# Attention masks of the second pair of key heads: written into the banks by VectorE instead of multiplied in by TensorE

## The chip, the cores and the metric

The kernel runs on one core of a Trainium2 chip. The metric is the device time of one launch in microseconds (us). The program is written engine by engine: each engine has its own list of instructions in a fixed order, and the engines wait for each other only through semaphores.

## The reference, cut to what matters

The input is 8 sequences of 256 tokens with 128 features. The first layer adds a two-way state-space block and a mixture of experts; it takes the first three quarters of the time and isn't touched. The second layer adds a routed expert block and two attention blocks one after the other, first a causal one (global), then one with a window of 32 tokens (local). Only the attention is touched:

```
scores = einsum('bhqd,bhkd->bhqk', q, k) / sqrt(8)
scores = where(mask, scores, -1e30)        # 16 heads, 4 key heads, head width 8, 256 tokens
probs  = softmax(scores);  out = einsum('bhqk,bhkd->bhqd', probs, v)
# global: mask = (query >= key);   local: 0 <= query - key < 32
```

## The kernel before, in words

**Tiling.** A "sequence" `b` runs from 0 to 15: 0 to 7 are the eight sequences under the causal mask, 8 to 15 the same ones under the window. Each sequence has three blocks of 128 keys by 128 queries, in the order of `BLOCKS` (L237): two diagonal ones and one of earlier keys with later queries. Each block is done as two units, the even unit for key heads 0 and 1 and the odd unit for key heads 2 and 3. Unit `U` therefore has `b = U // 6`, and there are 96 units. Key head `kv` owns PSUM bank `kv`, so odd units always use banks 2 and 3.

**One unit.** TensorE's `scores(U)` (L1886) first waits until ScalarE has read the bank pair two units earlier (`probs_ready`, `U - 1`). On a diagonal block it then writes the mask (0 or -30000) into both banks, one product of an identity with the broadcast mask per bank (L1902, 512 columns), and adds the two score products on top (L1910). For the window, the block of earlier keys is only a corner of 32 keys by 32 queries, masked by L1899 and multiplied by L1907; under the causal mask that block needs no mask. ScalarE's `exps(U)` takes the exponential of both banks into `probs` (L995). `average(t)` (L1933, L1930) multiplies the probabilities of both units of a block with the values; four such products carry `av_done`, and ScalarE copies the result out (L1002).

**The order.** `attention_timeline()` (L188) writes the order of everything around the units by hand. Time is counted in slots, one per unit, and the pattern repeats every 12 slots (two sequences, a "group" `G`, of which there are 8). Within a slot TensorE does what is due first and the unit last; the readers (VectorE, ScalarE) take turned queries and keys first, then the unit, then the rest. In a group, by slot:
- slots 0, 3, 4, 6, 9, 10: `turn`, the transposition of keys or queries on TensorE (L1828, L1834) into bank 7 and VectorE's copy out of it (`copy_turned`: L1433 for keys, L1435 for queries);
- slots 1, 5, 7, 11: `back`, the transposition of the attention's result on TensorE (L1941), also through bank 7, and VectorE's division `head_out` (L1465, L1468);
- the preparation of the next group, through bank 6: T at slot 10 (L1770, copied by ScalarE's L905), L at 0, Q at 1 (TensorE L1776, VectorE L1367, L1369), K at 3 (L1774, then L914, L1376, L1378, L1384), then the norms `sqr` at 4 (L920, L1389), `inv` at 5 (L926, L1396), `split` at 6 (ScalarE L931, L933, VectorE L1400, L1402);
- slot 7: the root mean square of the group after the next one, `rms`: ScalarE L902, VectorE L1309 and L1311 (`rms_sums`), GpSimd's power L590, then VectorE's L1317 (`rms_scale`), which waits for it. Groups 0 to 5 have one;
- slots 7 and 9: the output product of the group before, O1 (L1770, ScalarE L937) and O2 (TensorE L1776, VectorE's L1406 and, under the window, L1410).

The loops that walk this order are `for ev in AT_ORDER` on TensorE and `for ev in AT_READERS` on VectorE and ScalarE. VectorE skips the units.

Of the kernel before, what the change touches and what calls it, by code (L numbers as in the profile page):

```python
# [23 lines left out]
P = 128  # L24
D = 128
SEQS, SEQ = 8, 256
# [13 lines left out]
GROUP = HEADS // KV  # L40
LAT = 32
WINDOW = 32
# [50 lines left out]
    "m_sum", "m_mean", "m_sq", "m_step", "m_pow", "m_done", "q_sq", "q_var", "q_pow", "q_done", "early_exp",  # L93
    "rms_sq", "rms_sum", "rms_var", "rms_pow", "rms_done", "prep_ready", "prep_free",
    "rope_a", "roped", "v_ready", "qk_sq", "qk_sum", "qk_var", "qk_ln", "qk_inv", "qk_normed", "qk_hi", "qk_split",
    "turn_q", "turn_copied", "scores_ready", "probs_ready", "av_done", "den_done",
    "ones_ready", "av_copied", "out_ready",
]

# [137 lines left out]
BLOCKS = ((0, 0), (1, 1), (0, 1))  # L237
UNITS1 = 2 * SEQS * len(BLOCKS) * KV // 2
# [6 lines left out]
FILL_AT = {e: LATER[2 * (e - 1):2 * e if e < EXPERTS - 1 else None] for e in range(1, EXPERTS)}  # L245
TURN = {ev: n for n, ev in enumerate(ev for ev in FILL + AT_ORDER if ev[0] in ("turn", "back"))}
PREP = {ev: n for n, ev in enumerate(ev for ev in FILL + AT_ORDER if ev[0] in ("T", "L", "Q", "K", "O1", "O2"))}


def shared_before(q):  # L250
# [44 lines left out]
def build(nc, a, out):  # L295
    with ExitStack() as ctx:
        def sb(name, shape, dt=F32):
            return ctx.enter_context(nc.sbuf_tensor(name, shape, dt))

        sem = {name: ctx.enter_context(nc.semaphore(name)) for name in SIGNALS}  # L300

        ps = ctx.enter_context(nc.psum_tensor("ps", [P, 8, 512], F32))
# [82 lines left out]
        masks = sb("masks", [P, 3, P], F16)  # L385
# [66 lines left out]
        def after(eng, name, count):  # L452

            if not (isinstance(count, int) and count <= 0):
                eng.wait_ge(sem[name], count)
# [81 lines left out]
        def _(pool):  # L537
# [71 lines left out]
            for ev in MAIN_READERS:  # L609
# [38 lines left out]
                elif ev[0] == "dt":  # L648
                    _, g, half = ev
                    n = HALVES * g + half  # L650
                    pool.wait_ge(sem["side_free"], SIDE[ev] + 1)
                    pool.wait_ge(sem["u_ready"], g + 1)
                    after(pool, "drive_ready", drives_before(STATES * HALVES * max(g - 1, 0)))
                    if g > 1:
                        pool.wait_ge(sem["side_ready"], SIDE["t", g - 2] + 1)
                    pool.tensor_tensor(dtu[:, g % 2, half], dt[:, g % 2, half], u_s[:, g % 2, half], ALU.mult) \
                        .then_inc(sem["dtu_ready"], 1)
                    if n == 0:
                        pool.wait_ge(sem["dtu_ready"], 1)
                        pool.wait_ge(sem["e0_down"], PAIRS0)  # L660
                        drive_half(0, 0)
                elif ev[0] == "down" and ev[1] % 2:
                    b = ev[1] // 2
                    pool.wait_ge(sem["ln0_var"], b + 1)
                    pool.tensor_tensor(seqstat[:, b % 2, 3], seqstat[:, b % 2, 2], halfc[:, 0:2], ALU.pow) \  # L665
                        .then_inc(sem["ln0_pow"], 1)
# [14 lines left out]
        def _(act):  # L681
# [72 lines left out]
            def copy_y(ev):  # L754
                _, g, half = ev
                act.wait_ge(sem["e0_added"], PAIRS0)
                act.wait_ge(sem["side_ready"], SIDE[ev] + 1)
                if g:
                    act.wait_ge(sem["side_ready"], SIDE["finish", g - 1] + 1)
                act.activation(yT[:, half], side, ACT.Copy).then_inc(sem["side_free"], 1)  # L760
# [128 lines left out]
            def prepare(ev):  # L889
# [5 lines left out]
                if kind == "rms":  # L895
                    if l:
                        act.wait_ge(sem["prep_free"], PREP["O2", k] + 1)
                    elif k < 3:
# [4 lines left out]
                elif kind == "T":  # L903
                    act.wait_ge(sem["prep_ready"], PREP[ev] + 1)
                    act.activation(xmT[:, cols_k], ps[:, PREP_BANK], ACT.Copy, scale=cols[:, 2 + l:3 + l]) \  # L905
                        .then_inc(sem["prep_free"], 1)
                elif kind == "L":
                    act.wait_ge(sem["prep_ready"], PREP[ev] + 1)
                    act.activation(latT[:, cols_k], ps[0:LAT, PREP_BANK], ACT.Copy).then_inc(sem["prep_free"], 1)
                elif kind == "K":  # L910
                    act.wait_ge(sem["prep_ready"], PREP[ev] + 1)
                    act.wait_ge(sem["ones_ready"], 2)
# [22 lines left out]
                elif kind == "O1":  # L935
                    act.wait_ge(sem["prep_ready"], PREP[ev] + 1)
                    act.activation(xmT[:, cols_k], ps[:, PREP_BANK], ACT.Copy).then_inc(sem["prep_free"], 1)  # L937
# [76 lines left out]
        def _(dve):  # L1014
# [336 lines left out]
            def prepare(ev):  # L1351
# [11 lines left out]
                elif kind == "Q":  # L1363
                    dve.wait_ge(sem["prep_ready"], PREP[ev] + 1)
                    after(dve, "roped", G)
# [62 lines left out]
            def copy_turned(b, part):  # L1428

                dve.wait_ge(sem["turn_q"], TURN["turn", b, part] + 1)  # L1430
                if part == 0:
                    after(dve, "scores_ready", 6 * (b - 1))
                    ins = dve.tensor_copy(kT[:, b % 2], ps[:, TURN_BANK, 0:SEQ])  # L1433
                else:
                    ins = dve.tensor_copy(qT[:, b % 2, :, (part - 1) * P:part * P],  # L1435
                                          ps[:, TURN_BANK].rearrange("p (j n) -> p j n", n=P))
                ins.then_inc(sem["turn_copied"], 1)
# [21 lines left out]
            def head_out(n):  # L1459

                o = ps[:, BACK_BANK].rearrange("p (j g d) -> p g j d", j=GROUP, g=KV)
                dve.wait_ge(sem["turn_q"], TURN["back", n] + 1)
                if n >= 2:
                    dve.wait_ge(sem["turn_copied"], TURN["back", n - 2] + 1)
                dve.reciprocal(den[:, n % 2].rearrange("p (g j) -> p g j", g=KV), o[:, :, :, HD]) \  # L1465
                    .then_inc(sem["den_done"], 1)
                dve.wait_ge(sem["den_done"], n + 1)
                dve.tensor_tensor(heads[:, n % TILES].rearrange("p (g j d) -> p g j d", g=KV, j=GROUP),  # L1468
                                  o[:, :, :, 0:HD],
                                  den[:, n % 2].rearrange("p (g j) -> p g j", g=KV).unsqueeze(3)  # L1470
                                  .broadcast_to([P, KV, GROUP, HD]), ALU.mult).then_inc(sem["turn_copied"], 1)

            for ev in AT_READERS:
                if ev[0] == "turn":
                    copy_turned(ev[1], ev[2])
                elif ev[0] == "back":
                    head_out(ev[1])
                elif ev[0] not in ("unit", "average", "copy"):
                    prepare(ev)
# [3 lines left out]
        def _(pe):  # L1483
# [393 lines left out]
            for k in range(4):  # L1877
                pe.wait_ge(sem["e_turned"], k + 1)
                after(pe, "e_added", k - 1)
                for t in range(4):  # L1880
                    for s in range(2):
                        last = pe.matmul(ps[:, 4 + k % 2, t * D:(t + 1) * D], slotT[:, s, 4 * k + t], eo[:, 2 * k + t // 2, s],
                                         start=(s == 0), stop=(s == 1))
                last.then_inc(sem["e_comb"], 1)

            def scores(U):  # L1886

                b, t = U // 6, U // 2
                kt, qt = BLOCKS[t % 3]
                l, r = b // SEQS, b % 2  # L1890
                kvs = (2 * (U % 2), 2 * (U % 2) + 1)
                corner = l and kt != qt
                if t % 3 < 2:
                    pe.wait_ge(sem["turn_copied"], TURN["turn", b, 1 + t % 3] + 1)
                after(pe, "probs_ready", U - 1)
                near = slice(P - WINDOW, P)
                for kv in kvs:
                    if corner:
                        pe.matmul(ps[near, kv, 0:GROUP * WINDOW], ident16[:, near],  # L1899
                                  masks[:, 2, 0:WINDOW].unsqueeze(1).broadcast_to([P, GROUP, WINDOW]), start=True, stop=False)  # L1900
                    elif kt == qt:
                        pe.matmul(ps[:, kv], ident16[:], masks[:, l].unsqueeze(1).broadcast_to([P, GROUP, P]),  # L1902
                                  start=True, stop=False)
                for kv in kvs:
                    g = slice(32 * kv, 32 * kv + 32)
                    if corner:
                        last = pe.matmul(ps[near, kv, 0:GROUP * WINDOW], kT[g, r, near], qT[g, r, :, P:P + WINDOW],  # L1907
                                         start=False, stop=True)
                    else:
                        last = pe.matmul(ps[:, kv], kT[g, r, kt * P:(kt + 1) * P], qT[g, r, :, qt * P:(qt + 1) * P],  # L1910
                                         start=(kt != qt), stop=True)
                last.then_inc(sem["scores_ready"], 1)

            def average(t):
# [129 lines left out]
```

## Time and profile before

| what | us |
|---|---|
| median of 3 runs | 864.99 (861.15 to 867.09) |
| the profiled execution, its own time | 863.02 |
| its span, from the first to the last instruction | 860.2 |

The page of the profile gives, besides the span, the busy time of each engine, the span in 40 slices with the granted TensorE clock, the chain of work that ended last, and the costliest groups of instructions by line. "PEld" is TensorE's weight load, which runs beside its products. Rows of consecutive products overlap in the profile; how long TensorE is really held by a group is read from the start of one group to the start of the next, or from the chain, whose pieces don't overlap.

### The profile page before, as it was taken

The page shows a single profiled execution, that of the slowest core. Times are in us where ns is not written, and L with a number is a line of the kernel's source. Part 1 is how long each engine was busy: PE and PEld are TensorE (multiplying, and loading weights), DVE is VectorE, ACT ScalarE, POOL GpSimd, SP SyncE. Part 2 cuts the span into 40 slices and gives each one's busy share as a digit, 9 for nine tenths or more (in the row PEclk, how much of TensorE's full clock was granted, in tenths as well). Part 3 has the DMA queues.
Part 4 walks back from the last instruction along what each step waited for, and adds up shares of the span by engine and source line. Part 5 has one row for each costly group of instructions (what it writes and reads, how often), then busy time and mean ns, then how long its engine had stood idle before and what let it go on. Part 6 is the DMA issues. An engine that isn't in the chain of part 4 may idle for free.

```text
span 860.2 us, 13124 instructions
## 1 busy us (share of the span) xinstructions
PE 693.0 (81%) x4243; PEld 480.8 (56%) x4243; DVE 584.4 (68%) x851; ACT 591.6 (69%) x1220; POOL 415.3 (48%) x362
## 2 busy tenths in 40 slices
PE   5798959697886978879768766688897898898886
PEld 5586936365664665656646645576683333333433
DVE  6343669897997988969778879886325445545542
ACT  3443448888988888888787886854635667766663
POOL 4300039798796987969878779860000000000000
PEclk8898979789899898988978977979998999999999
DMA  3222435465464453635635447700200000000000
GB/s 108 99 79 76 153 97 193 140 168 169 123 191 133 158 169 123 190 130 152 183 96 151 154 123 204 255 12 1 74 26 1 1 1 1 1 1 1 13 14 24
DMA packets 48130, 85.78 MB, mean 100 GB/s; under 512 B 6320, under 2 KB 11448, under 8 KB 48064
## 3 DMA queue, kind: packets, MB, share of 16 engines
q1 hardware_dynamic: 48064, 84.96, 32.5%
q8 instruction: 34, 0.56, 0.3%
q14 instruction: 32, 0.26, 0.1%
HBM read 83.37 MB, written 1.57 MB: 99 GB/s over the span
## 4 chain that ended last, share of the span: by engine, by line
PE 35%; ACT 24%; issue 14%; DVE 10%; POOL 2%; DVEq 0%; POOLq 0%; ACTq 0%
ACT scaled L791 6%; ACT ps L775 5%; PE ps L1643 5%; PE ps L1933 3%; PE ps L1592 3%; ACT decay_sb L775 3%; PE ps L1623 3%; PE ps L1902 2%; PE ps L1910 2%; DVE moe L1088 2%; DVE ps L1088 2%; PE ps L1596 2%; PE ps L1637 2%; PE ps L1941 2%; DVE hc L1096 1%
## 5 line engine op out<-in xcount | busy, mean ns | idle before, releaser
L577 POOL TENSOR_TENSOR drive<-dtu,b_sb 128x512 f32<-128x512 f32 x160 | 202.8, 1275 | 1.2 <-DMA b_sb<-bc_rows 0.5
L585 POOL TENSOR_TENSOR hc<-moe,c_sb 128x512 f32<-128x512 f32 x128 | 162.9, 1273 | 44.0 <-DVE moe L1088 43.9
L1088 DVE TENSOR_TENSOR_SCAN moe<-ps,drive 128x512 f32<-128x512 f32 x128 | 153.2, 1197 | 0.0
L1643 PEld LDWEIGHTS ps<-ident,hc 128*128 128x128 f32 x1024 | 133.1, 156 | 32.6 <-issue 26.4
L1643 PE MATMUL ps<-ident,hc 128*128 128x128 f32 x1024 | 150.3, 299 | 0.0
L1088 DVE TENSOR_TENSOR_SCAN ps<-decay_sb,ps 128x512 f32<-128x512 f32 x96 | 117.4, 1223 | 37.6 <-PE ps L1623 22.1
L995 ACT ACTIVATE probs<-ps 128x1024 f32<-128x1024 f32 (+1 forms) x96 | 87.9, 916 | 77.2 <-PE ps L1910 67.0
L1623 PE MATMUL ps<-ident,scaled 128*128 128x128 f32 x384 | 66.9, 302 | 67.8 <-ACT scaled L791 65.5
L791 ACT ACTIVATE scaled<-dtuT,bT 128x128 f32<-128x128 f32 x384 | 121.4, 388 | 0.0
L775 ACT ACTIVATE ps<-dt,negA 128x510 f32<-128x510 f32 x160 | 105.9, 676 | 2.2 <-DVE ps L1100 1.7
L590 POOL TENSOR_TENSOR stat<-stat,halfc 128x4 f32<-128x4 f32 x7 | 7.0, 1006 | 202.7 <-DVE stat L1311 202.7
L1623 PEld LDWEIGHTS ps<-ident,scaled 128*128 128x128 f32 x384 | 48.2, 154 | 81.7 <-ACT scaled L791 80.5
L1096 DVE TENSOR_TENSOR hc<-ps,c_sb 128x512 f32<-128x512 f32 x128 | 84.9, 664 | 0.0
L775 ACT ACTIVATE decay_sb<-dt,negA 128x510 f32<-128x510 f32 x96 | 68.2, 710 | 0.0
L1088 DVE TENSOR_TENSOR_SCAN ps<-ps,drive 128x512 f32<-128x512 f32 x32 | 39.2, 1224 | 22.6 <-ACT ps L775 20.3
L1933 PE MATMUL ps<-probs,v_ring 128*32 128x512 f32 x320 | 45.9, 648 | 0.0
L665 POOL TENSOR_TENSOR seqstat<-seqstat,halfc 128x2 f32<-128x2 f32 x8 | 5.6, 696 | 75.8 <-DVE seqstat L1235 75.8
L1902 PE MATMUL ps<-masks,ident 128*128 128x512 f16 x128 | 41.1, 405 | 0.0
L708 ACT ACTIVATE hT<-ps,wbuf 128x256 f32<-128x256 f32 x64 | 25.9, 472 | 19.5 <-PE ps L1694 19.4
L1941 PE MATMUL ps<-ident,avT 128*128 128x128 f32 x128 | 21.1, 289 | 17.4 <-DVE qT L1435 15.9
L1592 PE MATMUL ps<-u_s,w_x 128*104 128x512 f32 x32 | 28.2, 1037 | 7.2 <-DVE acc L1136 4.3
L1709 PEld LDWEIGHTS ps<-wbuf,hT 128*128 128x128 f32 x256 | 31.0, 193 | 3.1 <-issue 2.6
(264 smaller groups left out, 1207.1 us busy)
## 6 DMA issues: line engine op xcount, KB each, us to landing
b_sb<-bc_rows SPq DMA_DIRECT2D x128, 256.0 KB, 3.3
c_sb<-bc_rows SPq DMA_DIRECT2D x128, 256.0 KB, 3.4
wbuf<-in_pack SPq DMA_DIRECT2D x16, 514.0 KB, 3.4
wbuf<-in_pack SPq DMA_DIRECT2D x8, 512.0 KB, 4.1
x_sb<-in_x SPq DMA_DIRECT2D x4, 256.0 KB, 3.6
out<-x_sb SPq DMA_DIRECT2D x4, 256.0 KB, 2.3
w_in<-in_w_in SPq DMA_DIRECT2D x1, 512.0 KB
bc_rows<-bcx SPq DMA_DIRECT2D x8, 64.0 KB, 2.9
```

The costliest lines, as they stand in the source:

```text
L577: pool.tensor_tensor(drive_of(N, half), dtu[:, N // STATES % 2, half], b_sb[:, N % B_RING], ALU.mult) \
L585: pool.tensor_tensor(hc[:, 2 * (N % DEEP) + half], h_of(q), c_sb[:, N % C_RING], ALU.mult).then_inc(sem["hc_pooled"], 1)
L775: act.activation(seqs(decay_bank(q))[:, :, lo:lo + SEQ - 1], seqs(dt[:, g % 2, half])[:, :, lo:lo + SEQ - 1], ACT.Exp, scale=negA[:, g // ...
L791: last = act.activation(scaled[:, n % 2, block], dtuT[:, block], ACT.Copy, scale=bT[:, t, j:j + 1])
L995: act.activation(probs[keys, t % 3, heads_u, 0:width], ps[keys, heads_u, 0:width], ACT.Exp, scale=HD ** -0.5).then_inc(sem["probs_ready"], 1)
L1088: dve.tensor_tensor_scan(h_of(q)[:, turn], decay_bank(q)[:, turn], source[:, turn], 0.0, ALU.mult, ALU.add).then_inc(sem["scan_done"], 1)
L1096: dve.tensor_tensor(hc[:, 2 * (N % DEEP)], h_of(q), c_sb[:, N % C_RING], ALU.mult).then_inc(sem["hc_ready"], 1)
L1592: last = pe.matmul(ps[0:XROWS, SIDE_BANK], w_x[:, dr, h2], u_s[:, g % 2, h2], start=(h2 == 0), stop=(h2 == HALVES - 1))
L1623: last = pe.transpose(ps[:, H_BANKS[N % OWN_H], block], scaled[:, n % 2, block], ident[:])
L1643: last = pe.matmul(ps[:, Y_BANK + half, block], hc[:, 2 * (N % DEEP) + half, block], ident[:], start=False, stop=True, is_transpose=True, ...
L1902: pe.matmul(ps[:, kv], ident16[:], masks[:, l].unsqueeze(1).broadcast_to([P, GROUP, P]), start=True, stop=False)
L1933: last = pe.matmul(ps[g, AV_BANK + qt], v, probs[:, t % 3, kv], start=(t % 3 < 2), stop=(t % 3 != 1))
```

## The change

Odd units from 3 on that have a mask, so both diagonal blocks of every sequence and under the window also the corner, no longer get it from TensorE. VectorE writes it into banks 2 and 3 with one copy for both (128 x 1024 elements, or 32 x 256 for a corner), and TensorE's first score product adds to what is there. VectorE waits for the same event as TensorE did (`probs_ready`, `U - 1`), and its copy stands in its order ahead of the even unit before, in slot `U - 1`, behind a turned copy of that slot and behind everything of the slots before. TensorE waits for it in `scores(U)` on a new semaphore, `bank_masked`. Those are 31 diagonal units (15 under the causal mask, 16 under the window) and 8 corners. Even units and unit 1 stay as they were.

```diff
+def masked_by_vector(U):
+    b, (kt, qt) = U // 6, BLOCKS[U // 2 % len(BLOCKS)]
+    return 1 < U < UNITS1 and U % 2 == 1 and (kt == qt or b >= SEQS)
+
+MASKED_UNITS = [U for U in range(UNITS1) if masked_by_vector(U)]
...
+            def mask_banks(U):
+                b, (kt, qt) = U // 6, BLOCKS[U // 2 % len(BLOCKS)]
+                l = b // SEQS
+                dve.wait_ge(sem["probs_ready"], U - 1)
+                if kt == qt:
+                    ins = dve.tensor_copy(ps[:, 2:4].rearrange("p v (j q) -> p (v j) q", q=P),
+                                          masks[:, l].unsqueeze(1).broadcast_to([P, 2 * GROUP, P]))
+                else:
+                    near = slice(P - WINDOW, P)
+                    ins = dve.tensor_copy(ps[near, 2:4, 0:GROUP * WINDOW].rearrange("p v (j q) -> p v j q", q=WINDOW),
+                                          masks[near, 2, 0:WINDOW].unsqueeze(1).unsqueeze(1).broadcast_to([WINDOW, 2, GROUP, WINDOW]))
+                ins.then_inc(sem["bank_masked"], 1)
+
             for ev in AT_READERS:
+                if ev[0] == "unit" and masked_by_vector(ev[1] + 1):
+                    mask_banks(ev[1] + 1)
...
+                seeded = masked_by_vector(U)
+                if seeded:
+                    pe.wait_ge(sem["bank_masked"], MASKED_UNITS.index(U) + 1)
...
-                for kv in kvs:
+                for kv in () if seeded else kvs:
                     if corner:
                         pe.matmul(ps[near, kv, 0:GROUP * WINDOW], ident16[:, near],
...
-                                         start=(kt != qt), stop=True)
+                                         start=(kt != qt), stop=True, skip_group_check=seeded)
```

## Rows read from the trace of the kernel before

**Rows 1.** The page, busy time of the engines over the span
```profile
PE 693.0 (81%) x4243; PEld 480.8 (56%) x4243; DVE 584.4 (68%) x851; ACT 591.6 (69%) x1220; POOL 415.3 (48%) x362
```
**Rows 2.** The attention's stretch: us, busy by engine, PEclk, DMA share, GB/s
```profile
647.10:859.00 211.90, 178.58 (x1253) 77.27 (x1252) 103.70 (x211) 132.45 (x193) 6.04 (x6) 0.95 0.02 5
```
**Rows 3.** Who waited for whom from 640 us on: total, times, longest
```profile
PE ps L1941 <- DVE qT L1435: 15.9, 12, 2.5
...
DVE xm L1317 <- POOL stat L590: 6.7, 6, 1.1
```
**Rows 4.** Slots 7 to 10 of group 1 in order of time
```profile
697.08 0.59 PE L1902 MATMUL ps<-masks,ident 128*128 128x512 f16 x2
697.60 0.39 PE L1910 MATMUL ps<-qT,kT 32*128 32x512 f16 x2
697.79 0.69 DVE L1317 TENSOR_TENSOR xm<-xn,stat 128x512 f32<-128x512 f32 x1 [1.12 <-POOL stat L590]
698.40 0.42 DVE L1433 CAST kT<-ps 128x256 f16<-128x256 f32 x1
698.73 0.68 DVE L1406 TENSOR_TENSOR acc<-xn,ps 128x512 f32<-128x512 f32 x1
...
699.46 0.66 PE L1770 MATMUL ps<-ident,xm 128*128 128x128 f32 x4
700.05 0.39 PE L1910 MATMUL ps<-qT,kT 32*128 32x512 f16 x2
```
**Rows 5.** The chain that ended last, 700 to 730 us: start, length, what
```profile
702.34 0.33 PE ps L1834 x4
...
707.27 0.43 PE ps L1902 x2
707.70 0.32 PE ps L1910 x2
708.02 0.99 PE ps L1933 x8
...
716.04 0.54 PE ps L1910 x2
716.58 1.86 PE ps L1933 x8
```
**Rows 6.** Slots 5 to 7 of group 4, TensorE in order of time
```profile
792.17 0.63 PE L1941 MATMUL ps<-ident,avT 128*128 128x128 f32 x4 [1.73 <-DVE qT L1435]
792.73 0.28 PE L1899 MATMUL ps<-masks,ident 128*32 128x128 f16 x2
792.95 0.23 PE L1907 MATMUL ps<-qT,kT 32*32 32x128 f16 x2
```
**Rows 7.** Groups of VectorE by line and form, whole span
```profile
L1400 DVE TENSOR_TENSOR qs<-qk,qs 128x1024 f16<-128x1024 f32 x8 | 9.8, 1225 | 16.8 <-ACT ks L933 16.8
L1433 DVE CAST kT<-ps 128x256 f16<-128x256 f32 x16 | 6.7, 422 | 11.6 <-PE ps L1828 11.6
L1281 DVE CAST mask<-route 128x96 f16<-128x96 f32 x1 | 0.2, 209 | 0.0
```
**Rows 8.** Units 1 to 3 of group 7 in order of time
```profile
834.39 1.02 ACT L995 ACTIVATE probs<-ps 128x1024 f32<-128x1024 f32 x1 [0.48 <-PE ps L1910]
...
836.14 0.39 PE L1910 MATMUL ps<-qT,kT 32*128 32x512 f16 x2
```
**Rows 9.** The last of six stretches at half clock, and one after a like wait; columns as rows 2
```profile
818.30:821.80 3.50, 3.50 (x20) 1.48 (x13) 1.61 (x3) 1.18 (x3) 0.00 (x0) 0.51 0.00 0
...
791.00:795.00 4.00, 2.83 (x24) 1.21 (x24) 3.29 (x8) 2.11 (x5) 0.00 (x0) 1.00 0.00 0
```
**Rows 10.** TensorE after three waits in order of time: the longest, one more, one before unit 9
```profile
664.18 0.63 PE L1941 MATMUL ps<-ident,avT 128*128 128x128 f32 x4 [2.55 <-DVE qT L1435]
...
741.47 0.63 PE L1941 MATMUL ps<-ident,avT 128*128 128x128 f32 x4 [1.78 <-DVE qT L1435]
...
775.76 0.27 PE L1828 MATMUL ps<-ident,ks 128*128 128x128 f16 x2 [1.56 <-DVE moe L1468]
```

More of the change, by code:

```diff
@@ L95 @@
     "rope_a", "roped", "v_ready", "qk_sq", "qk_sum", "qk_var", "qk_ln", "qk_inv", "qk_normed", "qk_hi", "qk_split",
-    "turn_q", "turn_copied", "scores_ready", "probs_ready", "av_done", "den_done",
+    "turn_q", "turn_copied", "bank_masked", "scores_ready", "probs_ready", "av_done", "den_done",
     "ones_ready", "av_copied", "out_ready",
@@ L1907, in scores @@
                         last = pe.matmul(ps[near, kv, 0:GROUP * WINDOW], kT[g, r, near], qT[g, r, :, P:P + WINDOW],
-                                         start=False, stop=True)
+                                         start=False, stop=True, skip_group_check=seeded)
                     else:
                         last = pe.matmul(ps[:, kv], kT[g, r, kt * P:(kt + 1) * P], qT[g, r, :, qt * P:(qt + 1) * P],
-                                         start=(kt != qt), stop=True)
+                                         start=(kt != qt), stop=True, skip_group_check=seeded)
                 last.then_inc(sem["scores_ready"], 1)
```

## The prediction

> **What bounds the kernel now.** I read the page first. TensorE is busy for 81% of the span and no other engine for more than 69% [rows 1], but that is an average over very different stages, so I went to the stretch in which the edited code runs. The units start at 648 us and the last one is over at about 851 us. In that stretch TensorE is busy for 178.6 of 211.9 us, VectorE for 103.7, ScalarE for 132.5 [rows 2]: TensorE is the busiest engine, and VectorE looks half empty. Next I read who waits for whom [rows 3]. TensorE waits 12 times, 15.9 us in all, for VectorE's copy of turned queries, once 2.5 us. So the stretch is TensorE's own list, broken by places where a chain over VectorE, ScalarE and GpSimd ends last. Everything here is in order on each engine, so the question is for each unit: is VectorE's copy done when TensorE gets there?
>
> One place is special. In slot 7 of groups 0 to 5 VectorE sums squares, waits for GpSimd's power (six waits, the longest 1.1 us [rows 3]) and scales (L1317). In group 1 that scaling runs from 697.79 to 698.48, and TensorE's mask products of unit 9 start at 697.08, its score products at 697.60 [rows 4]. TensorE is thus 0.9 us ahead of VectorE there, and needs nothing of it.
>
> **What goes.** On the chain a pair of diagonal mask products holds TensorE for 0.43 us (707.27 to 707.70) [rows 5]. A pair of corner masks holds it for 0.22 us, from 792.73 to the score products at 792.95 [rows 6]. With 31 pairs and 8 corners TensorE loses 31 x 0.43 + 8 x 0.22 = 15.1 us of work. That is the most that can be gained directly; what is really gained depends on where VectorE's copy ends.
>
> **What the copy costs.** No row of before writes a mask from VectorE. The nearest is the cast out of PSUM: 256 elements take 422 ns; L1400, with 1024 elements, takes 1225 ns [rows 7]. Between them lie 1.05 ns an element and 0.15 us for the rest. From above the bound is therefore 1.22 us. From below: L1281 casts 96 elements from SBUF to SBUF in 209 ns, where those two would give 254 ns; two elements per 1.05 ns would give 204 ns; at that rate 1024 elements take 0.69 us, which would shorten each of the six stalls below by 0.53 us and with the smaller waits save some 4 us. I take 1.22 us, since the destination is PSUM as the source is in the nearest row, and 0.42 us for a corner (256 elements). The Trainium skill (VectorE: DVE Perf Modes, "Why PSUM operands drop a tier") says the same for 4-byte data: any operand in PSUM takes the two-port mode away, and an fp32 one leaves the base rate. By that page the slow end holds, and the sum is the one below; were the fast end true, the sum would be about 4 us less.
>
> **Unit 9, groups 0 to 5: a new stall.** VectorE's mask for unit 9 stands in slot 8, so behind everything of slot 7, and L1317 is the last of it. Call its end E (698.48 in group 1). The mask runs from just before E (successive VectorE operations overlap by 0.08 us) to E + 1.14, and with 0.12 us for the signal the score products start at E + 1.26, so at 699.74 and not 697.60. From there on TensorE has scores 0.32, average 1.00, turn 0.33 and the transpositions 0.60 until unit 10, so unit 10 starts at E + 3.5. Before, it started at 700.05, E + 1.57 [rows 4]: 1.95 us late. E itself doesn't move much, as it hangs on a chain from the exponential of unit 6 over L931, L933, unit 7's exponential, L937 and L902 to the sums. What was saved at units 7 and 9 is waited away here. Behind the mask wait VectorE's key copy (698.40) and L1406 (698.73) [rows 4], which TensorE's query turn and transpositions need; they end at E + 2.2, before TensorE comes to them, so they add nothing. Groups 1 to 5 have the same 1.57 us (group 0 has 1.25, so 2.3 us there): 2.3 + 5 x 1.95 = **12.1 us lost**.
>
> **The other units.** Unit 1 (groups 1 to 6): the mask runs while TensorE does the back transpositions and Q (L1776), 0.43 each, 2.6 us won. Unit 3: the mask must follow the exponential of unit 1. In groups 0 to 3 an average of 1.00 us lies between, and all 0.43 us is won, 1.7 in all; in groups 4 to 6 that average is the corner's short one, and about 0.25 is left, 0.75 in all. Unit 7 in groups 6 and 7, which have no rms: 0.73. Unit 9 there: 0.8. Unit 11 under the window: 4 x 0.22 = 0.9. Unit 5 under the window: the corner is won before a point where TensorE waits for a query copy, so I count half, 0.5. Sum **8.0 us won**. Group 7 has no preparation to hide behind: unit 1's exponential runs from 834.39 to 835.41 [rows 8], shifted by 0.2 because unit 1 itself waits for its mask; unit 3's mask ends at about 836.8 and its scores start at 836.95 and not 836.14: **0.8 us lost**.
>
> So far 12.1 + 0.8 - 8.0 = 4.9 us slower.
>
> **The clock.** TensorE's granted clock is 0.95 over the stretch [rows 2]. It falls to half (1.2 of 2.4 GHz) in six pieces of about 3.5 us, of which the last is shown [rows 9]; each comes after TensorE has stood idle. There are seven waits of 1.73 to 2.55 us for a query copy; the longest is at 664 us [rows 10]. Five of them are followed by such a piece, two, at 741 and at 792 us [rows 6, 9, 10], are not. One piece costs, on the chain, scores 0.54 for 0.32, average 1.86 for 0.99 [rows 5], and the same ratio on some 0.8 us more of turn and mask, in all some 1.5 us. At unit 9 TensorE will stand idle for 2.6 us (from the end of L1776 at 697.1 to 699.7), and what follows is work of TensorE alone. I take five in seven of six, so 4 pieces: **6.0 us lost**; the ends are 0 and 6 x 1.5 = 9.
>
> **The sum.** 863.0 of the profiled execution + 4.9 + 6.0 = 873.9, so 874 us. That execution is 2.0 us below the median of the runs shown, which lies inside their spread; I don't add it, but the range reaches up for it. A measurement of this kernel can tell about 1% (8.7 us) from no change, and 874 is 9 us over the median, on the edge.
>
> **The rivals.**
> 1. *The stall comes and the clock holds.* TensorE waited before unit 9 of these groups already, up to 1.56 us [rows 10], and no fall of the clock followed there. Then only the 4.9 us stand, less up to 1 us where unit 7's earlier exponential moves E: 863.0 + 4.4 = 867 us. Against it: 2.6 us is longer than any wait but one, and that one (2.55) was followed by it.
> 2. *TensorE is the bound and the masks hide.* If L1317 ended early enough for unit 9's mask to be done by 697.1, all 39 saved pieces would count: 863.0 - 15.1 = 848 us. It decides from the point at which E lies 1.3 us before TensorE is ready; the rows show it 1.4 us behind [rows 4], so for the whole of it the chain would have to move 2.7 us. A half of it, with the 0.69 us copy and the clock never falling, even at the six places where it falls now, would be 863.0 + 4.9 - 4 - 9 = 855. For it speaks only TensorE's busy share [rows 2].
> 3. *Both halves go wrong.* The copy is slower than 1.22 us or has more latency (each 0.1 us costs 0.6 us at unit 9), every stall is followed by half clock, and the other units win only 4 of their 8 us: 863.0 + 12.9 + 9 - 4 = 881 us.
> 4. *The change hardly does anything*, because the six stalls cost what the 33 other pieces win: at a copy of 0.69 us and no fall of the clock 863.0 + 4.9 - 4 = 864 us.
>
> **How the numbers follow.** The forecast, 868.5 to 877.5, 0.50; rival 1, 865 to 868.5, 0.18; rival 4 with its neighbours, 861 to 865, 0.09; rival 2, 0.06; rival 3, above 877.5, 0.17. The range that leaves out no more than two in ten takes in rivals 1 and 4 and half of rival 3: 863 to 881. Slower by over 1% means above 873.6: a little over half of the forecast and all of rival 3, 0.46. Faster by over 1%, below 856.3: most of rival 2, 0.05. Within 1%: 0.49.
>
> **What would show each step.** A new wait of TensorE's L1910 for VectorE's mask, six times some 2.5 us and small otherwise; the mask copy at about 1.22 us, 31 times, and 0.42 us, 8 times; from the end of L1317 to the scores of unit 10 about 3.5 us; L1902 and L1899 down by 62 and 16; VectorE's L1433 of slot 9 directly behind the mask; more than six pieces at half clock, the new ones just after unit 9. The prediction is wrong if the wait at unit 9 is short (the mask runs ahead of L1317, or L1317 comes earlier), if the copy takes 0.7 us, or if the number of pieces at half clock doesn't grow.

## The result and the profile after

| kernel | median us | runs | against the kernel before |
|---|---|---|---|
| before | 866.21 | 861.15 to 867.09 | |
| changed | 874.99 | 871.83 to 881.61 | 1.0126, 95% interval 1.0096 to 1.0156 |

The change makes the kernel 1.3% slower. The forecast was 874: a stall of 12.1 us, 0.8 us at the end and 6.0 us of clock, less wins of 8.0 us. It was counted from the 863.0 us of the profiled execution, which lies 3.2 us below the median of before, so the forecast growth of 10.9 us stands against 8.8 us between the medians here and 9.6 us in e8 below. One of the 17 runs of the kernel before that stand behind e1 to e4 took 2112.95 us; the ratios leave it out, and without it their median is 863.76 us. The profiled execution of the changed kernel took 881.61 us, the longest of its five; where sizes matter I use the profile of e8 below, the same kernel again, whose profiled execution took 874.32 us.

The waits of the changed kernel from 640 us on, columns as in [rows 3]:
```profile
PEld ps L1938 <- DVE ps L1488: 18.9, 16, 2.6
PE ps L1938 <- DVE ps L1488: 15.2, 9, 2.4
PE ps L1969 <- DVE qT L1444: 14.9, 10, 2.6
...
DVE xm L1326 <- POOL stat L599: 6.7, 6, 1.1
```
L1488 is VectorE's mask copy, L1938 the score product (L1910 before), L1969 the back transposition (L1941 before) and L599 GpSimd's power. The wait of TensorE for a mask is new, its longest is 2.4 us on the products, and the wait for GpSimd stands unchanged at 6.7 us in six. The groups of VectorE by form give the price of the copies, to be held against [rows 7]:
```profile
L1488 DVE CAST ps<-masks 128x1024 f32<-128x1024 f16 x31 | 37.9, 1224 | 4.1 <-ACT probs L1004 3.3
...
L1492 DVE CAST ps<-masks 32x256 f32<-32x256 f16 x8 | 3.5, 433 | 0.2
```
The slow end of the bounds holds to a hundredth (1.22 and 0.43 us for the forecast 1.22 and 0.42). Unit 9 of group 1 in order of time, the place of [rows 4]:
```profile
700.78 1.01 POOL L599 TENSOR_TENSOR stat<-stat,halfc 128x4 f32<-128x4 f32 x1 [29.57 <-DVE stat L1320]
...
701.82 0.69 DVE L1326 TENSOR_TENSOR xm<-xn,stat 128x512 f32<-128x512 f32 x1 [1.12 <-POOL stat L599]
702.43 1.22 DVE L1488 CAST ps<-masks 128x1024 f32<-128x1024 f16 x1
703.55 0.42 DVE L1442 CAST kT<-ps 128x256 f16<-128x256 f32 x1
...
703.71 0.39 PE L1938 MATMUL ps<-qT,kT 32*128 32x512 f16 x2 [2.44 <-DVE ps L1488]
703.89 0.68 DVE L1415 TENSOR_TENSOR acc<-xn,ps 128x512 f32<-128x512 f32 x1
...
704.02 1.24 PE L1961 MATMUL ps<-probs,v_ring 128*32 128x512 f32 x8
...
705.19 0.61 PE L1859 MATMUL ps<-ident,qs 128*128 128x128 f16 x4
```
Read it from the top: GpSimd, then the scaling to 702.51, then the mask to 703.65, and 0.06 us later TensorE's scores, after 2.44 us of idleness. Before, the scores began 0.88 us ahead of the scaling's end; now they begin 1.20 us behind it (forecast: 1.26). The turn (L1859, L1834 before) takes 0.61 us here and took 0.38 in the same place before:
```profile
698.96 0.38 PE L1834 MATMUL ps<-ident,qs 128*128 128x128 f16 x4
```
The windows of the changed kernel say why (columns as in [rows 2]); the first is the whole stretch, the second the time behind unit 9:
```profile
647.10:879.00 231.90, 181.97 (x1198) 80.93 (x1196) 142.79 (x251) 132.10 (x193) 6.04 (x6) 0.86 0.02 5
...
704.60:708.00 3.40, 3.40 (x22) 1.88 (x14) 0.69 (x1) 1.32 (x2) 0.00 (x0) 0.53 0.00 0
```
TensorE's granted clock is at half just behind the stall. The chain of the changed kernel shows the same stretch in pieces that don't overlap. The mask copy is on it. Behind it the turn holds TensorE for 0.54 us, where [rows 5] have 0.33, and the average for 1.17 us, between the 0.99 and 1.86 of [rows 5].
```profile
700.78 1.02 POOL stat L599
...
702.43 1.23 DVE ps L1488
703.66 0.05 issue
703.71 0.39 PE ps L1938 x2
704.09 1.17 PE ps L1961 x8
705.26 0.54 PE ps L1859 x4
705.80 0.85 PE ps L1795 x4
```

Each unit has one exponential on ScalarE, 96 in all, so their starts in order of time are a ruler along the stage. The table gives how much longer the step to a slot's exponential takes in e8 than in the kernel before, summed over the eight groups. A slot whose step ends in waiting for a mask, or in a slower TensorE, shows at once.

| slot | 0 | 1 | 3 | 5 | 6 | 7 | 8 | 9 | 10 | 11 | all |
|---|---|---|---|---|---|---|---|---|---|---|---|
| forecast, without clock | 0 | -2.4 | -1.9 | -0.5 | 0 | -0.7 | 0 | +11.3 | 0 | -0.9 | +4.9 |
| the change (e8) | +0.8 | -2.4 | -3.3 | +0.3 | -2.2 | -1.1 | +0.3 | +11.9 | +6.0 | -0.2 | +10.2 |

(Slots 2 and 4 are within 0.1 us; the forecast's 12.1 of slot 9 stands with the 0.8 won there in groups 6 and 7. It counts how late unit 10 starts, so it is to be held against slots 9 and 10 together, with the clock's part in them.) The span of e8 grew by 12.3 us: 10.2 between the first and the last unit, and 2.3 us lie before the first unit, in code that isn't touched.

### The profile page after: what moved, and what is told of

Its sections match the earlier page's. It is cut to its first block, busy times and chain, and to the rows that moved or that the text cites. A ratio compares the mean times of both kernels' runs of the same rounds, so it can differ in the third digit from the quotient of the medians.

```text
span 879.8 us, 13015 instructions
## 1 busy us (share of the span) xinstructions
PE 696.2 (79%) x4165; PEld 486.8 (55%) x4165; DVE 622.9 (71%) x890; ACT 591.0 (67%) x1220; POOL 415.6 (47%) x362
## 3 DMA queue, kind: packets, MB, share of 16 engines
HBM read 83.37 MB, written 1.57 MB: 97 GB/s over the span
## 4 chain that ended last, share of the span: by engine, by line
PE 42%; ACT 24%; issue 17%; DVE 13%; POOL 3%; DMA 0%; DVEq 0%; POOLq 0%; ACTq 0%
ACT scaled L800 5%; PE ps L1668 4%; ACT ps L784 4%; PE ps L1961 4%; PE ps L1617 3%; ACT decay_sb L784 3%; PE ps L1719 3%; PE ps L1734 3%; PE ps L1938 2%; PE ps L1662 2%; PE ps L1648 2%; DVE ps L1097 2%; DVE moe L1097 2%; DVE hc L1105 2%; PE ps L1969 1%
## 5 line engine op out<-in xcount | busy, mean ns | idle before, releaser
L599 POOL TENSOR_TENSOR stat<-stat,halfc 128x4 f32<-128x4 f32 x7 | 7.0, 1006 | 219.5 <-DVE stat L1320 219.5
L1961 PE MATMUL ps<-probs,v_ring 128*32 128x512 f32 x320 | 52.0, 726 | 0.0
L1938 PE MATMUL ps<-qT,kT 32*128 32x512 f16 x160 | 34.0, 426 | 15.6 <-DVE ps L1488 15.2
L1488 DVE CAST ps<-masks 128x1024 f32<-128x1024 f16 x31 | 37.9, 1224 | 4.1 <-ACT probs L1004 3.3
L1444 DVE CAST qT<-ps 128x512 f16<-128x512 f32 x32 | 22.0, 689 | 23.6 <-PE ps L1859 23.6
L1969 PE MATMUL ps<-ident,avT 128*128 128x128 f32 x128 | 24.1, 319 | 16.2 <-DVE qT L1444 14.9
```

The lines of the kernel that those rows point to most:

```text
L1488: ins = dve.tensor_copy(ps[:, 2:4].rearrange("p v (j q) -> p (v j) q", q=P), masks[:, l].unsqueeze(1).broadcast_to([P, 2 * GROUP, P]))
L1961: last = pe.matmul(ps[g, AV_BANK + qt], v, probs[:, t % 3, kv], start=(t % 3 < 2), stop=(t % 3 != 1))
```

## The experiments

Each group of experiments ran on one chip and shares the runs of the kernel before there (median): 864.37 us for e1 to e4, 864.83 for e5 to e8, 863.38 for e9. "Unit 9" below is always unit 9 of groups 0 to 5. The mean granted clock is given for the stretch from the first unit to the end, where the kernel before has 0.95 [rows 2].

**e1: only unit 9.**
```diff
-    return 1 < U < UNITS1 and U % 2 == 1 and (kt == qt or b >= SEQS)
+    return U in range(9, 72, 12)
```


> VectorE masks only unit 9 of groups 0 to 5; the other 33 masked units go back to TensorE. Theory A (the mask of unit 9 queues behind the GpSimd wait and L1317, and TensorE waits some 2 us there, after which its clock falls): nearly the whole loss and none of the win stays, so the kernel before + 12 us of waiting + about 9 us of clock, 880 to 890 us, granted clock below 0.89. Theory B (each of the 39 waits costs a little, signal and copy): 6 of 39 of the loss, within 2 us of the kernel before. Theory C (the clock falls because TensorE has 15 us less work, not because it waits): clock as before, 0.90, and only the 12 us, 878 us.

Measured: 893.80 us, ratio 1.0332 (1.0283 to 1.0381). In the medians six of the 39 masks cost three times what all 39 cost. That ends B, and the loss is above A's band as well. The six runs fall into two groups, though: 883.32 and 886.00 us, and 893.55 to 895.58 us. The profiled execution is the one of 886.00, so the sizes by slot that follow are those of a run some 8 us shorter than the median. In it the step to slot 9 is longer by 12.7 us, as in the change, and all others but those of slots 10 and 0 by 1.3 us or less either way: slot 10 has +7.2, slot 0 +3.6. The clock:
```profile
647.10:882.00 234.90, 188.80 (x1244) 81.82 (x1242) 110.63 (x217) 132.74 (x193) 6.05 (x6) 0.87 0.01 4
```

**e2: all but unit 9.**
```diff
-    return 1 < U < UNITS1 and U % 2 == 1 and (kt == qt or b >= SEQS)
+    return 1 < U < UNITS1 and U % 2 == 1 and (kt == qt or b >= SEQS) and not U in range(9, 72, 12)
```


> The 33 other units are masked by VectorE, unit 9 of groups 0 to 5 by TensorE as before. Theory A: the wait is gone and the wins stay, 8.0 - 0.8 = 7 us below the kernel before (some 859 us), granted clock as before, 0.90. Theory B: 33 of 39 of the loss stays, some 873 us. Theory C: the clock still falls, below 0.89, and the time lies near 866 us.

Measured: 852.39 us, ratio 0.9862 (0.9830 to 0.9894), 12 us faster than before, where A had 7 (part of the difference is clock, as the account of the prediction shows). The wait for VectorE's mask has shrunk to 1.9 us in three:
```profile
PEld ps L1938 <- DVE ps L1488: 4.8, 11, 1.1
...
PE ps L1938 <- DVE ps L1488: 1.9, 3, 1.0
```
and the clock is better than before, not worse, which ends C:
```profile
647.10:849.00 201.90, 164.55 (x1202) 74.11 (x1200) 135.95 (x245) 132.16 (x193) 6.04 (x6) 0.97 0.02 5
```

**e3: unit 9's mask moved into the wait for GpSimd.**
```diff
                     rms_sums(G)
+                    if G >= 2:
+                        mask_banks(12 * (G - 2) + 9)
                     rms_scale(G)
...
-                if ev[0] == "unit" and masked_by_vector(ev[1] + 1):
+                if ev[0] == "unit" and masked_by_vector(ev[1] + 1) and ev[1] + 1 not in range(9, 72, 12):
```


> All 39 units masked by VectorE as in the change, but the mask of unit 9 in groups 0 to 5 moves up in VectorE's order, between the sums and the scaling, where VectorE waits 1.1 us for GpSimd anyway. Theory A: scores of unit 9 start about 0.1 to 0.4 us later than before the change instead of 2.1 us, so 860 us (6 us below the kernel before), clock 0.90. Theory B: no difference to the change, 875 us, as the number of copies and waits is the same. Theory C: clock below 0.89, about 867 us.

Measured: 858.70 us, ratio 0.9949 (0.9925 to 0.9973). The same 39 copies and 39 waits as in the change, and some 16 us less: the place of six copies in VectorE's order is what costs. In order of time, group 1:
```profile
697.57 0.17 DVE L1320 TENSOR_SCALAR stat<-stat 128x4 f32<-128x4 f32 x1
697.65 1.22 DVE L1490 CAST ps<-masks 128x1024 f32<-128x1024 f16 x1
697.82 1.01 POOL L599 TENSOR_TENSOR stat<-stat,halfc 128x4 f32<-128x4 f32 x1 [27.26 <-DVE stat L1320]
698.86 0.69 DVE L1326 TENSOR_TENSOR xm<-xn,stat 128x512 f32<-128x512 f32 x1
698.92 0.39 PE L1940 MATMUL ps<-qT,kT 32*128 32x512 f16 x2 [0.62 <-DVE ps L1490]
```
The copy and the power run side by side, and the scaling, which waited 1.12 us before, waits for nothing. The steps to slots 9 and 10 together are where they were before (+1.2, -1.2). So the mask products saved at unit 9 win nothing: TensorE waits 0.62 us for the copy in their place. e2, which leaves these masks with TensorE, is 6.3 us faster than e3. At slots 9 and 10 the two profiles differ by only 0.9 us; 1.3 us more lie ahead of the first unit, in code that neither touches, and the mean clock is 0.95 in e3 and 0.97 in e2. Why they differ in that isn't shown.

**e4: the waits without the savings.** VectorE's masks are written and waited for, then TensorE multiplies its own in, which overwrite them; that part of TensorE's work is done twice over.
```diff
-                for kv in () if seeded else kvs:
+                for kv in kvs:
```


> VectorE writes the masks and TensorE waits for them as in the change, but then TensorE multiplies its masks in all the same (they overwrite VectorE's), so the waits are there and nothing is saved. Theory A: the change + 8 us of lost wins + 6 x 0.43 us behind the wait of unit 9, 884 to 888 us. If TensorE's work on masks was worth its whole 15 us: 890 us or more. If it was worth nothing, because TensorE isn't the bound: 875 us as in the change.

Measured: 894.03 us, ratio 1.0351 (1.0320 to 1.0382), 19.6 us over the change (e8) and above A's 884 to 888 us. TensorE's work is worth a lot, more than the 10.6 us at which I had put it. The step to slot 9 is +18.4 us against the change's 11.9 in its profile, which is more than the 2.6 us of masks behind the wait, and the clock is 0.88 against 0.91 in e8. How much of the rest is work and how much clock this run doesn't tell apart.

**e5: work for TensorE where it stands idle.** The change, with four products that are overwritten.
```diff
+                if U in range(9, 72, 12):
+                    pe.wait_ge(sem["probs_ready"], U - 1)
+                    for n in range(4):
+                        last = pe.matmul(ps[:, 2 + n % 2], ident16[:], masks[:, l].unsqueeze(1).broadcast_to([P, GROUP, P]),
+                                         start=True, stop=True)
+                    last.then_inc(sem["filled"], 1)
...
+                if U in range(9, 72, 12):
+                    dve.wait_ge(sem["filled"], U // 12 + 1)
```


> The change, and at unit 9 of groups 0 to 5 four more mask products of TensorE (0.86 us at full clock) into banks 2 and 3 ahead of VectorE's mask, which waits for them and overwrites them. They stand where TensorE would be idle, and end about when VectorE is ready. If the clock falls because TensorE stands idle there, the idle time of 2 to 2.7 us becomes 1.3 us, fewer pieces at half clock follow, and more work makes the kernel faster: 868 to 872 us against the change's 875, granted clock back towards 0.90. If the clock has nothing to do with it: the change's time or up to 3 us more.

Measured: 870.54 us, ratio 1.0065 (1.0037 to 1.0092); the change on the same chip (e8) 874.40. More work on TensorE, 3.9 us less time. In its profile the step to slot 9 is as long as in the change (+11.6), but that to slot 10 is -1.3 where the change has +6.0. Group 1 in order of time: the wait has fallen from 2.44 to 1.58 us, and the turn has its full-clock length again.
```profile
699.90 0.69 DVE L1326 TENSOR_TENSOR xm<-xn,stat 128x512 f32<-128x512 f32 x1 [1.12 <-POOL stat L599]
700.51 1.22 DVE L1490 CAST ps<-masks 128x1024 f32<-128x1024 f16 x1
...
701.79 0.39 PE L1946 MATMUL ps<-qT,kT 32*128 32x512 f16 x2 [1.58 <-DVE ps L1490]
...
702.11 1.06 PE L1969 MATMUL ps<-probs,v_ring 128*32 128x512 f32 x8
...
703.11 0.40 PE L1861 MATMUL ps<-ident,qs 128*128 128x128 f16 x4
...
703.88 0.39 PE L1946 MATMUL ps<-qT,kT 32*128 32x512 f16 x2
```
Unit 10's scores thus start 3.29 us behind the scaling's end at 700.59, where the forecast had 3.5. The windows of e5 over the 3.4 us that begin with unit 9's scores in group 1, and over the time behind unit 9 in group 2, columns as in [rows 2]:
```profile
701.80:705.20 3.40, 3.22 (x26) 1.45 (x26) 1.63 (x4) 1.92 (x2) 0.00 (x0) 1.00 0.00 0
731.30:734.70 3.40, 3.40 (x20) 1.87 (x22) 1.23 (x3) 1.62 (x3) 0.00 (x0) 0.50 0.02 5
```
In group 1 the clock holds at 1.00, where the change had 0.53 behind its scores. It holds so in five of the six places, where TensorE stood idle for 1.39 to 1.58 us; in group 2 it was 1.79 us, and the clock fell. Over the stretch the mean clock is 0.93, against 0.91 in e8 and 0.95 before: falls at other places remain.

**e6: unit 9's mask written twice.**
```diff
+                if U in range(9, 72, 12):
+                    ins.then_inc(sem["masked_once"], 1)
+                    dve.wait_ge(sem["masked_once"], U // 12 + 1)
+                    ins = dve.tensor_copy(ps[:, 2:4].rearrange("p v (j q) -> p (v j) q", q=P),
+                                          masks[:, l].unsqueeze(1).broadcast_to([P, 2 * GROUP, P]))
                 ins.then_inc(sem["bank_masked"], 1)
```


> The change, with VectorE's mask of unit 9 in groups 0 to 5 written twice, one copy after the other. If TensorE waits for VectorE's list there and for nothing else, each of the six stalls grows by the whole 1.22 us: 7.3 us over the change, and no more than 4 us of clock on top: 882 to 886 us. If something else ended the wait, less than 7 us.

Measured: 884.65 us, ratio 1.0239 (1.0214 to 1.0263), 10.3 us over the change. L1497 is the second copy:
```profile
PEld ps L1943 <- DVE ps L1497: 23.2, 6, 4.1
PE ps L1943 <- DVE ps L1497: 22.1, 6, 3.9
...
PE ps L1943 <- DVE ps L1488: 1.9, 3, 1.0
```
Six waits of 22.1 us in all. In e8 all nine waits of L1938 for a mask come to 16.3 us, and 1.9 of it is the three others, so six took 14.4: they grew by 7.7 us, 1.28 each, for a copy of 1.23. So VectorE's list is what ends this wait.

**e7: the change where it pays.**
```diff
-    return 1 < U < UNITS1 and U % 2 == 1 and (kt == qt or b >= SEQS)
+    return 1 < U < UNITS1 and U % 2 == 1 and (kt == qt or b >= SEQS) and not U in range(9, 72, 12) and U not in (85, 87)
```


> The change without unit 9 of groups 0 to 5 and without units 1 and 3 of the last group, which go back to TensorE's products: all places where the rows of the change show TensorE waiting for a mask. e2 was 0.9862 of the kernel before; the two units are worth 0.2 + 0.2 us and what their delay costs the tail, 0.4 us: 0.8 us more, so 851.6 us where the kernel before has 864.4.

Measured: 853.75 us, ratio 0.9893 (0.9859 to 0.9926), its runs from 851.01 to 858.73. Faster than both kernels, and not to be told from e2 (0.9862): in the profiles the last group is 0.8 us shorter than in e2, as expected, but that is less than the runs spread.

**e8: the change again.** No edit.

> The changed kernel as it is, on the same chip as e5 to e7, to compare them with: 1.0126 of the kernel before, 875 us.

Measured: 874.40 us, ratio 1.0124 (1.0099 to 1.0149). Its nine waits of L1938 on TensorE:
```profile
PE ps L1938 <- DVE ps L1488: 16.3, 9, 2.5
```
and its windows, where the clock has 0.91:
```profile
647.10:872.00 224.90, 172.22 (x1196) 77.82 (x1194) 142.49 (x251) 132.29 (x193) 6.05 (x6) 0.91 0.02 6
```

**e9: only unit 9, with e5's filler.** The edits of e1 and e5 together.

> e1 (VectorE masks only unit 9 of groups 0 to 5) with the filler of e5 (four more products of TensorE there, ahead of VectorE's mask). e1 took 29 us more than the kernel before, though the starts of unit 9 account for only 12.7 us of it. If the other 17 us are the clock that falls behind the stall, most of them go: 878 to 882 us, granted clock 0.89 or more. If they are something else, about 890 us or more stay.

Measured: 876.01 us, ratio 1.0148 (1.0118 to 1.0177). That is below the expected 878 to 882 us. Of the 29 us of e1's median 17 are gone, and the 12.6 us left are what the profile shows at slot 9 alone (+12.6; slot 10 -0.1, no other above 1.0). The clock is nearly back at the level of before (0.95):
```profile
647.10:872.00 224.90, 183.38 (x1265) 80.34 (x1264) 110.55 (x217) 132.75 (x193) 6.04 (x6) 0.94 0.02 5
```
So the median of e1 divides into some 12.6 us of stall and some 17 us that go when TensorE has something to do ahead of the stall. The stalls that are left fit this: behind the two of 2.01 us (groups 1 and 2) the clock still falls to half, behind the four of 1.57 to 1.65 us it holds at 1.00.

## Why the prediction was right, and where its sizes were off

- **The bound.** TensorE's own list, broken by chains: right. e4 shows that its work counts, e2 that less of it is faster.
- **The copy's price**, 1.22 and 0.42 us: measured 1.224 and 0.433. By the Trainium skill (VectorE: DVE Perf Modes, "Why PSUM operands drop a tier") an operand in PSUM leaves VectorE no two-port mode, and an fp32 one stays at the base rate. The trace here agrees: 1224 ns for 1024 elements and 433 ns for 256, 1.03 ns an element.
- **The stall at unit 9**, 12.1 us: there, and too large by 1.4 us. Its cause is shown three ways: the loss goes with these six masks alone (e1, e2), with their place in VectorE's order (e3), and grows by a second copy's length (e6). Its size without the clock can be read in e5, where unit 10's scores start 3.28 to 3.50 us behind the end of L1326 in the five places at full clock. Before, they started 1.24 us behind it in group 0, 1.57 in groups 1 to 3 and 1.78 in groups 4 and 5; the prediction took 1.57 for these two as well. With group 2 taken like its neighbours that makes 2.16 us once and 1.71 or 1.72 us five times, 10.7 us. The 0.12 us for the signal measured 0.06.
- **The clock at unit 9**, 6.0 us for four more pieces of 1.5 us: in e8 the clock falls behind all six stalls, not four. Here are the first and the last place, after idle times of 2.14 and 2.44 us:
```profile
673.80:677.20 3.40, 3.40 (x20) 1.48 (x13) 0.69 (x1) 0.95 (x2) 0.00 (x0) 0.50 0.00 0
...
813.70:817.10 3.40, 1.67 (x10) 0.30 (x10) 3.28 (x5) 1.02 (x1) 0.00 (x0) 0.51 0.00 0
```
  Unit 10's scores start 4.05 to 5.31 us behind the end of L1326 there, which is 0.8 to 1.8 us more than in e5 at full clock, 7.4 us in all and 1.2 us a piece. So there were more pieces, each a little cheaper. Stall and clock together come to 18.1 us, as forecast, because the one was too large by as much as the other was too small: that is luck. That the stall brings the clock down is shown by e5 and e9, where a shorter idle time with more work brings it back; whether the shorter idle time or the work does it they don't tell apart.
- **The wins**, 8.0 us less the 0.8 us lost in group 7: near. e3, whose mean clock is the 0.95 of before, gains 7.8 us between the first and the last unit, against 7.2. Unit 1 was right to 0.1 us. Unit 3 brought 3.3 us net where I had 1.9; in groups 1 and 2 it is 0.7 us each and not 0.43, the term that was sized from one piece of the chain. The corners brought 1.05 us at slot 5 of groups 4 to 7 and 0.2 at slot 11, together about their 1.4 us; slot 5 has +0.3 in the table because of groups 1 and 2, which have no corner. e2 gains 10.2 us, but not by masks alone: slot 6, for which the sum had no term, brings 2.3 us net, of which groups 2, 4 and 6 bring 3.1: there the kernel before has a piece at half clock (at 716, 767 and 818 us) and e2 has none.
- **The count of pieces.** Pieces at half clock of 3.4 us lose 1.7 us of full clock each. 1 minus the mean clock, times the stretch, is 10.6 us before (six pieces), 20 in e8 (0.09 x 224.9, about 12) and 32 in the first profile of the change (0.14 x 231.9, about 19). So the number differs a lot between executions of one kernel. Between the first unit and the last, the first profile took 17.4 us more than before and e8 10.2: 7 us for 7 pieces.
- **Rival 1**, the stall with the clock held, is what e5 comes near to: 5.7 us over the kernel before, against the 4.9 forecast, with the clock held in five of the six places and not quite that of before on the whole.
- **Rival 2.** The masks don't hide at unit 9. At the other units they mostly do, and there its reason, TensorE's work, is right.
- **Left open**: why most runs of e1 lose more to the clock than the change does, though TensorE has more work in it; how e4's 19.6 us over the change divide; and why the first unit starts up to 2.9 us later in some of these kernels, in code that isn't touched.

## What to carry to other kernels

A half idle engine isn't a free one: before giving it work, look at what stands directly ahead of the new instruction in its list, above all a wait for a third engine, and whether the engine that will wait was ahead of it until now. If such a wait is there, put the new work inside it, or leave that one place out, which was the faster of the two here (852.39 us in e2 against 858.70 in e3); 6 places of 39 turned a gain of 12 us into a loss of 9 to 10. And count a stall of TensorE at more than its length, because the work behind it may run at half clock.

## What the runs showed of the hardware

TensorE's clock answers to a stall in a way that makes extra work pay: four products of 0.86 us in all (an estimate, at 0.43 us a pair), whose results are thrown away, took 3.9 us off the change (874.40 to 870.54 us) and some 17 us off e1 (29.4 to 12.6 us over the kernel before, on two chips).

Idle times of TensorE that are much alike need not bring the same clock: of the seven waits of 1.73 to 2.55 us before, five were followed by a piece at half clock; of the six of 2.14 to 2.49 us at unit 9 in e8, all six. And one kernel can run at quite different clocks: the changed one showed 0.86 and 0.91 over the stretch in two profiled executions of 881.61 and 874.32 us.

The price of a stall isn't a plain sum in the medians: the six masks alone cost 29.4 us (e1), the 33 others alone win 12.0 us (e2), and together they cost 9.6 us (e8) and not 17.4. In the profiled executions it nearly is, because the one of e1 is a short one: between the first unit and the last e1 has +22.8 us, e2 -10.2, and e8 +10.2 where the sum would be 12.6.
